# First expert matrix as upper and lower parts in three one-pass products, and a first stage in pairs of tiles

### What does this kernel compute?

```python
# x (6250, 256); src, dst (200000,), sorted by dst; sh (200000, 4); e8 (200000, 8); z (6250, 1)
def gnn(xn, z, src, dst, sh, e8):
    s = (xn by W_sc) * z / 8                   # per node
    h = (xn by W_lin1) * z / 8                 # per node
    w = silu(e8 @ fc_w0 / sqrt(8)) @ fc_w1 / 8 # per edge
    y = segment_sum(products of w, h[src], sh, by dst) / 4
    return c_s * s + c_x * (y by W_lin2) * z / sqrt(128)
x = x + gnn(layernorm(x), ...)
t = layernorm(x)                               # t goes to the experts
probs = softmax(t @ router_w.T)                # top 2 of 8, weights made to sum to 1
for e in range(8):
    y = y + combine[:, e] * (gelu(t @ w1[e] + b1[e]) @ w2[e] + b2[e])
out = x + t + y
```

### What was edited?

The first expert matrix and its input are each split into an upper part (the low twelve bits of the f32 word cleared, then copied to type float32r) and a lower part (the rest, as float32r), and each f32 product becomes three float32r products. VectorE masks and subtracts, ScalarE copies the upper part. The weights are fetched and split in the first four groups of the second stage instead of being loaded in the first stage; the node chunk is split once per chunk.

```diff
             def up_mms(pe, c, k, e, tiles):
+                n = tiles * P
                 for m in range(2):
                     for b in range(2):
-                        last = pe.matmul(h_ps[:, m, 0:tiles * P], w1_s[:, e, b, m * P:(m + 1) * P], tnT[k][:, b, 0:tiles * P], start=(b == 0), stop=(b == 1))
+                        w_high, w_low = w1_hi[:, e, b, m * P:(m + 1) * P], w1_lo[:, e, b, m * P:(m + 1) * P]
+                        pe.matmul(h_ps[:, m, 0:n], w_high, t_hi[k][:, b, 0:n], start=(b == 0), stop=False)
+                        pe.matmul(h_ps[:, m, 0:n], w_high, t_lo[k][:, b, 0:n], start=False, stop=False)
+                        last = pe.matmul(h_ps[:, m, 0:n], w_low, t_hi[k][:, b, 0:n], start=False, stop=(b == 1))
                 last.then_inc(up_mm, 1)
+            def mask_w1(dve, e):
+                dve.wait_ge(stage_in[e % 2], 16 * (e // 2) + 16)
+                since(dve, w_hi_done, e - 1)
+                dve.tensor_scalar(yT[:, 2 * (e % 2):2 * (e % 2) + 2, :].bitcast(I32), g_s[e % 2][:, :, :].bitcast(I32), HIGH, None, ALU.bitwise_and).then_inc(w_masked, 1)
+                dve.wait_ge(w_masked, e + 1)
+                dve.tensor_tensor(w1_lo[:, e, :, :], g_s[e % 2][:, :, :], yT[:, 2 * (e % 2):2 * (e % 2) + 2, :], ALU.subtract).then_inc(w_lo_done, 1)
+            def mask_t(dve, c, k, n):
+                dve.wait_ge(X_done, c + 1)
+                dve.tensor_scalar(tn[:, :, 0:n].bitcast(I32), tnT[:, :, 0:n].bitcast(I32), HIGH, None, ALU.bitwise_and).then_inc(t_masked, 1)
+                dve.wait_ge(t_masked, c + 1)
+                dve.tensor_tensor(t_lo[k][:, :, 0:n], tnT[:, :, 0:n], tn[:, :, 0:n], ALU.subtract).then_inc(t_lo_done, 1)
+            def round_t(act, c, k, n):
+                act.copy(t_hi[k][:, :, 0:n], tn[:, :, 0:n]).then_inc(t_hi_done, 1)
...
+                            if isinstance(g, int) and g < NE // 2:
+                                mask_w1(dve, 2 * g)
+                                mask_w1(dve, 2 * g + 1)
...
                             if r == 2 and exists(cA):
                                 shift(cA)
+                                split(cA, kA)
```

```diff
-                        act.activation(hrow[u][:, :], lin_ps[t % 2][:, 0:D], ACT.Copy, scale=z_h[:, t:t + 1]).then_inc(h_ready, 1)
+                act.copy(hrow[u][:, 0:n, :], lin_ps[p % 2][:, 0:n, :]).then_inc(h_ready, 1)
...
-                for t in range(tiles):
-                    last = dve.scalar_tensor_tensor(xb[:, t, :], misc[:, t * D:(t + 1) * D], zcol[:, bass.ds(CT * c + t, 1)], xb[:, t, :], ALU.mult, ALU.add)
-                last.then_inc(o_taken, 1)
+                dve.tensor_tensor(xb[:, 0:tiles, :], misc[:, 0:tiles * D].rearrange("p (t d) -> p t d", t=tiles), xb[:, 0:tiles, :], ALU.add).then_inc(o_taken, 1)
```

More of the change, by code:

```diff
@@ L8 @@
 F32 = mybir.dt.float32
+F32R = mybir.dt.float32r
 I32 = mybir.dt.int32
@@ L39 @@
 SKIP = 1.0e6
+HIGH = -(1 << 12)
 C_S = float(np.float32(np.sin(np.pi / 8.0)))
@@ L157, in gnn_moe @@
             mv = s1("mv", [P, NT, 2])
-            rstd = s1("rstd", [P, NT])
+            rz = s1("rz", [P, NT])
             std = s1("std", [P, NT])
             wlin_s = s1("wlin_s", [P, 2, P])
[L161 to L164, removed]
+            xn = [s1(f"xn{u}", [P, CT, D]) for u in range(3)]
+            xnT_p = [s1(f"xnT_p{u}", [P, CT, D]) for u in range(4)]
+            hrow = [s1(f"hrow{u}", [P, CT, D]) for u in range(4)]
             dst_a = s1("dst_a", [NG, GROUP + 1], I32)
             dst_i = s1("dst_i", [P, NG * GT], I32)
+            dst_f = s1("dst_f", [NG, GROUP + 1])
             diff = s1("diff", [NG, GROUP])
+            base_bf = s1("base_bf", [P, NG, SUBS])
             base_i = s1("base_i", [NG, 2, SUBS], I32)
@@ L189, in gnn_moe, with pair_tiles, load_of @@
             bad_ready, bad_ps = sem("bad_ready"), sem("bad_ps")
+            def pair_tiles(p):
+                return min(CT, NT - CT * p)
+            def load_of(t):
+                return next(c for c, (a, b) in enumerate(LOADS) if a <= t < b)
             with nc.Block() as block:
@@ L204, in _ @@
                                      bases[SUBS + j:SUBS + j + 1, :].to_broadcast((RANKS, NG))).then_inc(base_in, 16)
[L205 to L217, removed]
+                    for p in range(PAIRS):
+                        u, n = p % 4, pair_tiles(p)
+                        sp.wait_ge(xnT_ready, p + 1)
+                        sp.dma_start(xnT_d[p, :, 0:n, :], xnT_p[u][:, 0:n, :]).then_inc(xnT_out[u], 16)
+                        if n < CT:
+                            sp.dma_start(xnT_d[p, :, n:CT, :], xnT_p[u][:, 0:CT - n, :]).then_inc(xnT_out[u], 16)
+                        sp.wait_ge(h_ready, p + 1)
+                        sp.dma_start(h_table.rearrange("(t p) d -> p t d", p=P)[:, CT * p:CT * p + n, :], hrow[u][:, 0:n, :]).then_inc(h_out[u], 16)
+                        if p == PAIRS // 2:
+                            for k in range(2):
+                                load_src(sp, k, k)
+                                load_sh(sp, k, k)
+                                load_e8(sp, k, k)
+                            load_z(sp, 0)
@@ L224, in _ @@
+                    for c, (a, b) in enumerate(LOADS[:3]):
+                        pool.dma_start(X_all[:, a:b, :], xt[:, a:b, :]).then_inc(x_in[c], 16)
                     chain = Chain(pool, pool_step)
@@ L228, in _ @@
                                                   base=0, pattern=[[-1, P]], channel_multiplier=1))
+                    pool.sem_inc(pool_const, 1)
+                    for c, (a, b) in enumerate(LOADS):
+                        if c >= 3:
+                            pool.dma_start(X_all[:, a:b, :], xt[:, a:b, :]).then_inc(x_in[c], 16)
                     chain.then(pool.iota(riota[:, :], [[1, RANKS]], base=0, channel_multiplier=0, allow_small_or_imprecise_dtypes=True))
@@ L235, in _ @@
                                              allow_small_or_imprecise_dtypes=True))
-                    pool.sem_inc(pool_const, 1)
-                    pool.wait_ge(x_in[CHUNKS - 1], 16)
-                    pool.dma_start(w1_s[:, :, :, :], w1).then_inc(moe_w_in, 16)
+                    chain.then(pool.memset(bad[:, :], 0.0))
+                    pool.wait_ge(dst_in, 16 * 2)
+                    pool.tensor_copy(base_f[:, :, :], base_i[:, :, :])
+                    chain.then(pool.tensor_copy(dst_f[:, :], dst_a[:, :]))
@@ new lines, in _ @@
+                    chain.then(pool.tensor_tensor(diff[:, :], dst_f[:, 1:GROUP + 1], dst_f[:, 0:GROUP], ALU.subtract))
+                    chain.then(pool.tensor_scalar(diff[:, :], diff[:, :], 0.0, None, ALU.is_lt))
+                    n = GROUP // 2
+                    while n > 1:
+                        chain.then(pool.tensor_tensor(diff[:, 0:n], diff[:, 0:n], diff[:, n:2 * n], ALU.add))
+                        n //= 2
+                    chain.then(pool.tensor_tensor(bad[0:NG, 0:1], diff[:, 0:1], diff[:, 1:2], ALU.add))
@@ new lines, in _ @@
+                    chain.then(pool.tensor_tensor(bad[0:NG, 2:3], base_f[:, 0, 0:1], nodes[0:NG, :], ALU.subtract))
+                    chain.then(pool.tensor_tensor(diff[:, 0:SUBS], base_f[:, 1, :], base_f[:, 0, :], ALU.subtract))
+                    chain.then(pool.tensor_scalar(diff[:, 0:SUBS], diff[:, 0:SUBS], float(RANKS - 1), None, ALU.is_gt))
+                    chain.then(pool.tensor_tensor(diff[:, 0:2], diff[:, 0:2], diff[:, 2:4], ALU.add))
+                    chain.then(pool.tensor_tensor(bad[0:NG, 1:2], diff[:, 0:1], diff[:, 1:2], ALU.add))
@@ new lines, in _ @@
+                    chain.then(pool.tensor_scalar(bad[:, 3:4], bad[:, 2:3], float(DRIFT - 1), None, ALU.is_gt))
+                    chain.then(pool.tensor_scalar(bad[:, 5:6], bad[:, 2:3], float(-DRIFT), None, ALU.is_lt))
+                    chain.then(pool.tensor_tensor(bad[:, 0:1], bad[:, 0:1], bad[:, 1:2], ALU.add))
+                    chain.then(pool.tensor_tensor(bad[:, 3:4], bad[:, 3:4], bad[:, 5:6], ALU.add))
+                    pool.tensor_tensor(bad[:, 4:5], bad[:, 0:1], bad[:, 3:4], ALU.add).then_inc(bad_ready, 1)
@@ new lines, in _ @@
+                    pool.wait_ge(base_in, 16 * 6)
+                    chain.then(pool.tensor_copy(base_bf[:, :, :], base_b[:, :, :]))
+                    chain.then(pool.tensor_copy(rank[:, :], dst_i[:, :]))
+                    for q in range(QS):
+                        to = rank[:, :].rearrange("p (g q j) -> p g q j", q=QS, j=SUBS)[:, :, q, :]
+                        pool.tensor_tensor(to, to, base_bf[:, :, :], ALU.subtract)
+                    chain.then(pool.tensor_copy(ncol[:, :], ncol_i[:, :]))
@@ L239, in _ @@
+                    pool.tensor_tensor(ncol[:, :], ncol[:, :], off[:, :], ALU.add)
+                    pool.wait_ge(x_in[len(LOADS) - 1], 16)
                     pool.dma_start(w2_s[:, :, :, :], w2).then_inc(moe_w_in, 16)
@@ L256, in _ @@
[L256 to L260, removed]
+                    act.wait_ge(w_in, 16)
```

(138 more changed lines are left out.)

94 lines of the change are left out of this document (43 added, 51 removed).

### Where does the old version spend its time?

The page is one execution under the profiler, slowest core; times in us unless marked ns, Lnnn a source line. Parts: engine busy times, 40 slices in busy tenths (PEclk is TensorE's granted clock), DMA queues, the critical chain, the costliest instruction groups (busy, mean ns, idle before and its releaser), DMA issues.

```text
span 2230.7 us, 55481 instructions
## 1 busy us (share of the span) xinstructions
PE 2096.6 (94%) x21733; PEld 1507.0 (68%) x21733; DVE 1658.9 (74%) x3199; ACT 730.8 (33%) x1091; POOL 1542.5 (69%) x1582
## 2 busy tenths in 40 slices
PE   3767899999999999999999999999999999999998
PEld 2535476676676676676676676676676676676676
DVE  4466778778778778778778778778778778778753
ACT  2500233333333333333333333333333333333323
POOL 0177777777777777777777777777777777777700
PEclk8878799999999999999999999999999999999999
DMA  9643434434434434434434434434434434434400
GB/s 301 196 116 109 118 107 124 124 107 123 123 107 123 123 105 123 123 107 123 123 107 123 124 107 123 124 107 123 123 107 124 123 105 123 123 105 123 116 13 8
DMA packets 131829, 264.45 MB, mean 119 GB/s; under 512 B 36279, under 2 KB 77919, under 8 KB 131231
## 3 DMA queue, kind: packets, MB, share of 16 engines
q0 software_dynamic: 75360, 209.29, 32.4%
q1 hardware_dynamic: 54960, 51.20, 7.4%
q10 hardware_dynamic: 1264, 0.53, 0.1%
HBM read 241.49 MB, written 19.40 MB: 117 GB/s over the span
## 4 chain that ended last, share of the span: by engine, by line
PE 74%; DVE 8%; issue 5%; POOL 5%; ACT 3%; DVEq 0%; ACTq 0%; POOLq 0%; DMA 0%
PE pair L484 14%; PE w_ps L838 14%; PE e_ps L490 13%; PE y_ps L585 9%; PE y_ps L583 8%; PE pair L443 6%; POOL xs L689 5%; PE pair L828 3%; DVE mid L577 2%; PE pair L455 2%; DVE mid L576 2%; ACT L714 1%; PE pair L451 1%; PE pair L478 1%; ACT hid L714 1%
## 5 line engine op out<-in xcount | busy, mean ns | idle before, releaser
L689 POOL DMA_INDIRECT xs<-h_table,src_s x1564 | 1538.5, 984 | 481.5 <-issue 451.3
L575 DVE TENSOR_TENSOR mid<-w_ps,xs 128x512 f32<-128x512 f32 x392 | 270.1, 689 | 381.8 <-PE w_ps L838 334.6
L838 PE MATMUL w_ps<-fc_s,hid 64*128 64x256 f32 x3136 | 454.8, 409 | 1.1 <-ACT hid L714 1.1
L484 PE MATMUL pair<-tnT,w_s 128*128 128x256 f32 (+1 forms) x1600 | 387.7, 385 | 13.3 <-ACT hid L714 13.3
L490 PE MATMUL e_ps<-w_s,g_s 128*128 128x256 f32 x1568 | 390.7, 392 | 1.1 <-DVE X_last L566 0.7
L576 DVE TENSOR_TENSOR mid<-w_ps,xs 128x768 f32<-128x768 f32 x392 | 371.4, 947 | 0.0
L577 DVE TENSOR_TENSOR mid<-w_ps,xs 128x768 f32<-128x768 f32 x392 | 371.4, 947 | 0.0
L490 PEld LDWEIGHTS e_ps<-w_s,g_s 128*128 128x128 f32 x1568 | 283.1, 190 | 117.2 <-issue 85.0
L838 PEld LDWEIGHTS w_ps<-fc_s,hid 64*128 64x128 f32 x3136 | 275.3, 190 | 121.3 <-issue 96.4
L484 PEld LDWEIGHTS pair<-tnT,w_s 128*128 128x128 f32 x1600 | 285.9, 191 | 86.9 <-issue 24.6
L719 ACT COPY part<-y_ps 128x512 f32<-128x512 f32 x98 | 57.4, 586 | 868.9 <-PE y_ps L585 868.9
(11 more groups left out here) (110 smaller groups left out, 1168.3 us busy)
## 6 DMA issues: line engine op xcount, KB each, us to landing
xs<-h_table,src_s POOLq DMA_INDIRECT x1564
xnT_d<-xnT_all SPq DMA_DIRECT2D x50, 128.0 KB, 1.8
xnT<-xnT_d SPq DMA_DIRECT2D x25, 256.0 KB
X_all<-in_x SPq DMA_DIRECT2D x7, 896.0 KB, 12.1
e_s<-in_e SPq DMA_DIRECT2D x196, 32.0 KB
h_table<-hrow SPq DMA_DIRECT2D x49, 128.0 KB, 1.8
X<-in_x SPq DMA_DIRECT2D x24, 256.0 KB, 3.3
out<-X SPq DMA_DIRECT2D x24, 256.0 KB, 2.8
```

The source lines that it names most:

```text
L484: last = pe.matmul(h_ps[:, m, 0:tiles * P], w1_s[:, e, b, m * P:(m + 1) * P], tnT[k][:, b, 0:tiles * P], start=(b == 0), stop=(b == 1))
L575: dve.tensor_tensor(mk[:, :, 0:8:7, :], wk[:, :, 0:2, :], x_rows[:, :, None, 0:MUL].to_broadcast((P, n, 2, MUL)), ALU.mult)
L689: pool.indirect_dma_start(xs[v][:, q, pos, :], None, h_table, bass.IndirectOffsetOnAxis(ap=src_s[half][:, r * GT + q * SUBS + pos:r * GT + ...
L838: last = pe.matmul(w_ps[q % 2][:, par, h, :], hid[v][at, h, q * P:(q + 1) * P], fc1_s[at, :], start=True, stop=True)
```

### What were the times without the change?

| what | value |
|---|---|
| time, median of 3 runs | 2235.48 us |
| time of the profiled execution | 2232.56 us |
| its span | 2230.7 us |
| TensorE matmul busy | 2096.6 us (94%) |
| VectorE busy | 1658.9 us (74%) |
| GpSimd busy | 1542.5 us (69%) |
| ScalarE busy | 730.8 us (33%) |
| TensorE share of the chain that ended last | 74% |

### What happened to the run time?

The kernel now needs 1.5% less time.

The changed kernel takes 2200.02 us (median of 4, 2193.57 to 2203.81) against 2234.61 us for the kernel before, timed beside it: ratio 0.9845, 95% interval 0.983 to 0.9861, so 34.6 us less. The forecast was 2160 us, with a range from 2105 to 2210. The forecast gain of 75 us was over twice the measured one.

What follows compares the result with a forecast made beforehand. The prediction took TensorE to bound the kernel where the change acts. Its terms summed as 2235 - 87 + 25 + 8 - 15 = 2166 us; it forecast 2160 us, between 2105 and 2210.

Steps and rivals of the forecast that it cites:

- what bounds the kernel: Steady stretch of 860 us: TensorE bounds the kernel, busy 845 us, against VectorE 676 and GpSimd 657.
- The first expert matrix, forecast at 87 us less: TensorE, one expert on one chunk: twelve products in 1.37 us instead of eight records in 1.82; 87 us less over 24 chunks.
- The assumption that a float32r product of 256 columns takes a quarter of the f32 product: First expert matrix on TensorE: each new one-pass product takes 114 ns, against two records of 228 ns today.
- The eight half-width series of the last chunk: First expert matrix on the half-width last chunk: the change gives nothing there.
- TensorE's waits on VectorE, forecast at 25 us more: Step before the router's chain: VectorE's two split passes make TensorE wait about 1 us more per chunk, 25 us.
- The first stage, forecast at 15 us less: First stage, about 105 us, not held by TensorE: paired tiles, larger packets, earlier load and later matrix fetch save 15 us.
- Masking the weights in the first four groups, forecast at 8 us more: First four groups: masking eight weight matrices adds about 10 us of VectorE work, counted as 8 us.

### Why the forecast had the direction and not the size

**The main cause.** The time fell because TensorE needs less for the first expert matrix, 305.6 us instead of 362.6 for its 192 series of products (one expert on one full chunk each), and it fell by only 34.6 us (2234.6 to 2200.0) because GpSimd's gathers became the limit. A gather costs GpSimd 0.98 to 0.99 us of work on average and another 0.30 us of issue before the next, and the stream of 1564, from the first to the last, takes 2018.6 us before and 2019.6 us after: 20.6 us for each of the 98 groups of edges. TensorE needed 20.9 us a group before; relieved of the gathers it needs 20.5 now. With 2 of every 16 gathers left out, the changed kernel took 2167.5 us, 32.5 less, and the kernel before 2220.0 us, 13.9 less. Without the gathers' limit the whole change is thus worth 52.5 us, and the gathers took 18 us of it.

**The step that failed: what bounds the kernel.** The prediction took TensorE (845 of 860 us busy) for the limit and GpSimd (657 of 860) for an engine with room. TensorE was the limit of the steady stretch in the kernel before: from the ninth group to the 97th it took 1840.5 us with all gathers and with fewer. But GpSimd had no room for the saving. The busy time leaves out the issue time that stands before every gather: 667 gathers times 0.30 us are 200 us, and 657 plus 200 is 857 of 860 us. The idle column of its gathers said so in the kernel before, with 451 of 482 us put down to issue and only 30 us to a wait on another engine. There the gathers ran ahead of TensorE, into free buffers: TensorE's last message product started 39.1 us after the last gather, and in the changed kernel 18.7 us after it. The Trainium skill's page "Perfetto Trace Analysis", section "Identifying the Most-Contended Engine", takes the share of time in slices as a fair measure, for GpSimd, of how close the engine is to its roofline; here that share reads 76% on an engine that could not issue more gathers, so the measurement decides against it. The Trainium skill's page "Perfetto Trace Analysis", section "DMA Instruction — SWDGE (GPSIMD)", says that the interval shown ends when the last descriptor is written, not when the data has moved. The trace agrees that the data comes later: in the changed kernel the fourth gather ends at 94.2 us, and the first message product on VectorE waits for the rows until 96.07; no run here shows the moment of the last descriptor.

**The first expert matrix, forecast at 87 us less.** This term was too large by 30 us. The assumption that a float32r product of 256 columns takes a quarter of the f32 product was near: 0.117 us against 0.114 forecast. The sum of twelve was not: one expert on one chunk took 1.59 us instead of 1.37. Between its commonest neighbours, edge weights ahead and messages behind, a series costs about 0.1 us more at its first product and about 0.09 us more behind its last, in f32 (0.32 and 0.31 us against 0.216 inside) as in float32r (0.22 and 0.21 against 0.117). The forecast divided 1.82 us, with one such end in it, by the number of records and so quartered the end too, and the ends didn't shrink. Leaving float32r for f32 is not what costs it: ahead of the f32 products on the selection matrix the next product came after 0.117 us. The 1.82 us were also one of the shorter series; the mean was 1.89. So the gain is 0.30 us instead of 0.45, times 192 about 57 us. The eight half-width series of the last chunk, put at nothing, took 3.3 us more (11.3 instead of 8.0). Why the ends of a series cost more stays open.

**TensorE's waits on VectorE, forecast at 25 us more.** The forecast put these waits down to the two passes that split each chunk, and that was wrong. Without the two passes (0.42 and 0.68 us), from the fifth chunk on, the kernel took 2197.6 us, within the spread of the runs with them. Where the gathers don't limit, it took 2167.5 us with and without the passes. That TensorE waits more on messages in the changed profile (73 instead of 54 us) is no sign of the passes: in a stage paced by gathers VectorE waits for rows, and TensorE for VectorE. With fewer gathers TensorE's idle time before message products grew as well, from 50.9 to 64.8 us, and it was 68.3 us without the passes. So some 14 us more of waiting came with the change, for a reason that stays open.

**The first stage, forecast at 15 us less.** The first gather starts 10.9 us earlier (89.36 instead of 100.27). With the first matrix in f32 and its weights loaded in the first stage again it started 3.7 us earlier, and the kernel took 2227.2 us, 6.6 less than before. So the pairs, the earlier first load, the checks moved to GpSimd and the new place of z are worth about 7 us, and another 7 us of earlier start go with fetching the first matrix later. One start in one profile each is a rough measure: among the runs that keep the split the first gather started between 87.3 and 91.0 us.

**Masking the weights in the first four groups, forecast at 8 us more.** This wasn't tried by itself. TensorE's ninth group starts 183.4 us after the first gather in the changed kernel, and 183.5 us after it with the first matrix in f32 again, without the masking, so nothing of it shows while the gathers set the pace.

In sum, with fewer gathers in both kernels: the first matrix saves 52 us (56 in its full series, 363.1 to 307.4, less 3 in the half-width ones) and the first gather starts 12.5 us earlier; with 14 us more of waiting for messages that comes to 51, near the 52.5 us by which the two differ. Of this the gathers let 34.6 us through. The forecast of 2160 us was 40 us too low: 18 us for the gathers and 22 in its own terms. Of these the first matrix was 35 us too large, which 11 us too many for TensorE's waits (14 came, though not by the passes) and 8 us for the masking partly hid. That the range, to 2210 us, held the time was luck: nothing in the prediction allowed for a second engine at its limit.

### What carries over to other kernels?

For an engine that issues its own transfers, add the gap before each instruction to its busy time before you call it idle: count times (mean + issue gap) against the stretch. When two engines stand near 100% by that sum, a saving on one is worth little more than the distance to the other. Their paces in one repeated step give that distance, here 20.9 us a group against 20.6, and leaving out a few of the other's instructions in both kernels tests it. The time of a short series of products divided by their number carries the cost of its ends: price the ends apart, since here they didn't shrink with the products.

### What did the runs show of the hardware that was not expected?

- A float32r product of 256 columns took 0.117 us from start to start inside a series, an f32 product of the same size two records of 0.216 us. The first of a series took about 0.1 us longer behind the products that make the edge weights, and the message product behind a series came about 0.09 us later, with either type.
- The weight loads did not get shorter with the type, on average 189 ns for float32r and 191 ns for f32, both 128x128, and were hidden: the products came every 0.117 us.
- An indirect gather of 128 rows kept GpSimd 0.95 us in the plain case and 0.98 to 0.99 us on average, and the next started 0.30 us after it ended, in both kernels wherever it waited for nothing else.
- A bit mask over 128x512 32-bit integers took VectorE 0.42 us, an f32 subtraction of the same size 0.68 us.
